# Second cross attention of a two-layer decoder: maxima split in two operations in place, six natural scores instead of seven ahead of the loop

### What does this kernel compute?

```python
q = (x @ Wq + bq).reshape(B, N, NUM_HEADS, HEAD_DIM)
k = (y @ Wk + bk).reshape(B, M, NUM_HEADS, HEAD_DIM)
v = (y @ Wv + bv).reshape(B, M, NUM_HEADS, HEAD_DIM)
scores = jnp.einsum('bnhd,bmhd->bhnm', q, k) * scale
attn = jax.nn.softmax(scores, axis=-1)
out = jnp.einsum('bhnm,bmhd->bnhd', attn, v).reshape(B, N, IMAGE_DIM)
h = jax.nn.relu(out @ W1 + b1)
return h @ W2 + b2
```

### Which lines change?

The intermediate tile `MEH` goes. The high parts are written straight to their place in `NMX` (every 32nd column), after the wait for that buffer, and the rest is computed from there: two operations for each group instead of three. And `ahead` falls from 7 to 6, so every natural score from the seventh on stands two turned blocks later in TensorE's order than before; the places of `e_maxima` and `e_weigh` stay.

```diff
-        MEH = [first.sb(f"e_max_high{i}", NT * JY, f32r) for i in range(2)]
...
-            ahead = JY + 3
+            ahead = JY + 2
...
             def e_split_maxima(g):
                 dve.wait_ge(S["e_max"], maxima_done(JY * g + JY - 1))
-                o.did(V.tensor_copy(MEH[g % 2][:, :], ME[g % 2][:, :]))
                 if g >= 2:
                     dve.wait_ge(S["e_t"], g - 1)
-                o.wait()
                 nm = NMX[g % 2][:, :].rearrange("p (m c) -> p m c", c=BY)
-                whole, high = (b.rearrange("p (m o) -> p m o", o=1) for b in (ME[g % 2][:, :], MEH[g % 2][:, :].bitcast(f32)))
-                V.tensor_copy(nm[:, :, MX:MX + 1], high)
-                V.tensor_tensor(nm[:, :, MX + 1:MX + 2], whole, high, ALU.subtract).then_inc(S["e_max"], 1)
+                whole = ME[g % 2][:, :].rearrange("p (m o) -> p m o", o=1)
+                high = nm[:, :, MX:MX + 1]
+                o.did(V.tensor_copy(high, whole))
+                o.wait()
+                V.tensor_tensor(nm[:, :, MX + 1:MX + 2], whole, high.bitcast(f32), ALU.subtract).then_inc(S["e_max"], 1)
```

More of the change, by code:

```diff
@@ L1658, in e_split_maxima @@
                 dve.wait_ge(S["e_max"], maxima_done(JY * g + JY - 1))
-                o.did(V.tensor_copy(MEH[g % 2][:, :], ME[g % 2][:, :]))
                 if g >= 2:
                     dve.wait_ge(S["e_t"], g - 1)
+                nm = NMX[g % 2][:, :].rearrange("p (m c) -> p m c", c=BY)
+                whole = ME[g % 2][:, :].rearrange("p (m o) -> p m o", o=1)
+                high = nm[:, :, MX:MX + 1]
+                o.did(V.tensor_copy(high, whole))
                 o.wait()
-                nm = NMX[g % 2][:, :].rearrange("p (m c) -> p m c", c=BY)
-                whole, high = (b.rearrange("p (m o) -> p m o", o=1) for b in (ME[g % 2][:, :], MEH[g % 2][:, :].bitcast(f32)))
-                V.tensor_copy(nm[:, :, MX:MX + 1], high)
-                V.tensor_tensor(nm[:, :, MX + 1:MX + 2], whole, high, ALU.subtract).then_inc(S["e_max"], 1)
+                V.tensor_tensor(nm[:, :, MX + 1:MX + 2], whole, high.bitcast(f32), ALU.subtract).then_inc(S["e_max"], 1)
             def e_blocks(g):
```

### What does the profiler show before the change?

The page is one execution under the profiler, slowest core; times in us unless marked ns, Lnnn a source line. Parts: engine busy times, 40 slices in busy tenths (PEclk is TensorE's granted clock), DMA queues, the critical chain, the costliest instruction groups (busy, mean ns, idle before and its releaser), DMA issues.

```text
span 177.0 us, 3337 instructions; the slowest of 8 cores (174.6 to 177.0 us)
## 1 busy us (share of the span) xinstructions
PE 164.1 (93%) x1185; PEld 121.9 (69%) x1185; DVE 109.2 (62%) x306; ACT 101.5 (57%) x245; POOL 77.2 (44%) x145
## 2 busy tenths in 40 slices
PE   6589999999998979999999989999999999999992
PEld 2265967677664647959999656546776646699991
DVE  2527667766614566478954755599898223676675
ACT  3348696666933473656974554745775862573330
POOL 3303666666933349955920212399940000142240
PEclk9999999999999999999999999999999999999999
DMA  5799996940000000000000240000000000000001
GB/s 113 116 394 314 311 315 206 349 135 18 0 4 0 0 0 0 4 0 0 4 0 4 65 187 4 0 0 0 0 0 4 0 4 0 0 4 2 0 0 30
DMA packets 3139, 11.44 MB, mean 65 GB/s; under 512 B 338, under 2 KB 1619, under 8 KB 2356
## 3 DMA queue, kind: packets, MB, share of 16 engines
q1 hardware_dynamic: 3124, 11.24, 20.3%
HBM read 11.11 MB, written 0.13 MB: 64 GB/s over the span
## 4 chain that ended last, share of the span: by engine, by line
PE 65%; ACT 12%; DVE 12%; DMA 4%; issue 3%; SPq 1%; POOL 1%; DVEq 0%; ACTq 0%
PE PP L236 61%; ACT a_probs L1004 5%; DMA a_wqk<-in_wqk 4%; DVE e_max L1652 3%; DVE a_qk_low L1269 2%; DVE a_negmax L1301 2%; PE PP L702 2%; ACT a_qk_high L997 1%; ACT a_probsT L1012 1%; ACT e_probsT L1215 1%; PE PP L539 1%; PE PP L482 1%; DVE pack_start L1470 1%; ACT a_outT L1016 1%; ACT b_values_out L1039 1%
## 5 line engine op out<-in xcount | busy, mean ns | idle before, releaser
L376 POOL TENSOR_TENSOR rstd<-bn_mean_var,minus_half 128x2 f32<-128x2 f32 (+1 forms) x6 | 4.5, 755 | 41.6 <-DVE bn_mean_var L1241 40.9
L236 PE MATMUL PP<-ones_for_clock 128*128 128x512 bf16 x75 | 20.2, 407 | 1.3 <-POOL ones_for_clock L399 1.3
L1215 ACT ACTIVATE e_probsT<-PP 128x512 f32<-128x512 f32 x32 | 17.7, 601 | 6.3 <-PE PP L236 5.4
L1652 DVE TENSOR_REDUCE e_max<-PP 128x2 f32<-128x1024 f32 x16 | 18.8, 1217 | 1.7 <-PE PP L236 1.7
L1004 ACT ACTIVATE a_probs<-PP,a_negmax 128x256 f32<-128x256 f32 x32 | 14.8, 475 | 6.4 <-DVE a_negmax L1301 6.4
L414 POOL TENSOR_SCALAR a_probs<-a_probs,a_recip 128x256 f32<-128x256 f32 x32 | 14.9, 480 | 7.9 <-DVE a_recip L1313 7.7
L1470 DVE SCALAR_TENSOR_TENSOR pack_start<-PP,router,pack_start 128x128 f32<-128x128 f32 x50 | 14.3, 343 | 5.1 <-PE PP L236 5.0
L236 PEld LDWEIGHTS PP<-ones_for_clock 128*128 128x128 bf16 x75 | 7.1, 103 | 10.8 <-issue 4.6
L467 POOL TENSOR_TENSOR hidden<-silu,up 128x256 f32<-128x256 f32 x9 | 6.6, 735 | 14.4 <-ACT silu L1139 14.4
L236 PEld LDWEIGHTS PP<-e_q_with_max,e_k_stacked 128*128 128x128 f32 x64 | 9.5, 188 | 4.7 <-ACT e_probsT L1215 3.6
L1139 ACT ACTIVATE silu<-PP 128x512 f32<-128x512 f32 (+1 forms) x17 | 9.9, 581 | 4.7 <-PE PP L236 4.7
(11 more groups left out here) (266 smaller groups left out, 441.4 us busy)
## 6 DMA issues: line engine op xcount, KB each, us to landing
c_w<-in_w SPq DMA_DIRECT2D x2, 1024.0 KB, 13.4
pack_fw<-in_fw SPq DMA_DIRECT2D x1, 1104.0 KB, 12.0
f_gate<-in_fg SPq DMA_DIRECT2D x1, 1088.0 KB, 14.1
f_up<-in_fu SPq DMA_DIRECT2D x1, 1088.0 KB, 4.9
pack_cw<-in_cw SPq DMA_DIRECT2D x1, 1028.0 KB, 18.1
pack_ew<-in_ew SPq DMA_DIRECT2D x1, 838.0 KB
a_wqk<-in_wqk SPq DMA_DIRECT2D x1, 768.0 KB
pack_aw<-in_aw SPq DMA_DIRECT2D x1, 768.0 KB, 10.3
```

What stands on the lines that cost most here:

```text
L236: return mm_(o, l, r, start=first, stop=last)
L1215: A(PTE[k][:, 2 * j * N:(2 * j + 2) * N], pb(turned_bank(u)), ACT.Exp, scale=1.0 / math.sqrt(EY)).then_inc(S["e_exp"], 1)
L1652: V.tensor_reduce(ME[g % 2][:, :].rearrange("p (t j) -> p t j", j=JY)[:, :, j:j + 1], PP[k % 2][:, :].rearrange("p (t m) -> p t m", m=M), ...
```

### How fast was the old version?

| what | value |
|---|---|
| time, median of 3 runs | 179.87 us (179.44 to 180.58) |
| the profiled execution's own time | 178.84 us |
| its span on the slowest core | 177.0 us |
| spans of the 8 cores | 174.6 to 177.0 us |
| PE busy | 164.1 us (93%), 1185 matmuls |
| DVE busy | 109.2 us (62%) |
| ACT busy | 101.5 us (57%) |
| POOL busy | 77.2 us (44%) |
| chain that ended last, by engine | PE 65%, ACT 12%, DVE 12% |
| DVE e_max L1652 in that chain | 3% |
| DVE e_max L1652, busy in all | 18.8 us, 16 times |

### What happened to the run time?

The kernel now needs 1.8% more time.

The changed kernel took 183.5 us (median of 6 runs, 181.78 to 184.8); the kernel before took 180.59 us over 6 runs. The ratio is 1.0185, 95% interval 1.0134 to 1.0236: slower by 1.3 to 2.4%. (Ratios leave out runs in which one die of four cores was disturbed; 184.8 is such a run.)

A forecast was written before the change was run, and what follows sets the result against it. It took each natural score's place in TensorE's order as the bound, VectorE's maxima nearly keeping pace. `e_maxima` 3.1 us late, early gain included, less 0.8 us coming back, gave about 2.3 us net loss: 182.1 us, range 180.4 to 183.6.

The forecast's parts named there:

- What bounds the stage: Where the change acts, VectorE's row maxima, 1.22 us each, almost keep TensorE's pace, so each natural score's place in TensorE's order matters.
- The gain in front of the loop: Before the loop, a shorter split and one score fewer start turned blocks up to 0.85 us earlier; 0.3 us remains at second `e_maxima`.
- the shorter split: In each of four groups one small copy goes; the remaining copy and subtraction span 0.38 us, saving 0.3 us per split.
- The added waits: In later groups TensorE waits for score, maximum and split: `e_maxima` 1.27 us late, then 3.1 us late in the next group.
- Some of it comes back: During the stalls ScalarE works off its backlog, so TensorE then waits less for it: an estimated 0.8 us returned.
- The clock: No term of the forecast covered a fall of TensorE's granted clock behind the added waits.

### Why the prediction had the right side and too small a size

The main cause: with six natural scores in front instead of seven, and the loop's formula unchanged, every later score stands two turned blocks later in TensorE's order. The last score of a group is then one block ahead of the matmul that needs its maximum, and TensorE idles 1.5 us for VectorE in each of two groups and 0.55 us in another. From the stage's first `e_maxima` to the end of the span a core takes 61.2 us instead of 57.7, and 62.7 us where the clock falls. With only the count put back to seven it takes 57.4 us; with six in front but the later scores back at their places, 57.4 us as well; with the order alone changed and the old split kept, 62.2 us on the cores whose clock did not fall.

- **What bounds the stage: half right.** I said that VectorE's maxima keep almost TensorE's pace, so a score's place decides. The place did decide in the changed kernel, where VectorE idled 7.5 us ahead of its maxima. But before, `e_maxima` waited 0.18 us or nothing inside the loop: TensorE's own order set the pace.
- **The gain in front of the loop: came, and was gone at once.** I forecast turned blocks up to 0.85 us earlier, of which 0.3 us, from the shorter split, would remain at group 1's `e_maxima`. Counted from the start of the stage's first maximum, so that the split in front is included, the first turned block did start 0.80 us earlier (6.34 us instead of 7.14). But the second `e_maxima` came only 0.05 us earlier (10.73 us instead of 10.78). The term was mis-sized: I took 0.38 us for the copy and the subtraction that are left. In front of the loop they span 0.60 us, where the three operations had spanned 0.66, as the subtraction met a GpSimd operation and took 0.30 us instead of the 0.17 us of the later groups. Besides, the eighth score had moved back too, and VectorE idled 0.2 us for it.
- **The added waits: right in kind, short in size.** I built them as score, maximum, split, and put the third and fourth `e_maxima` 1.27 and 3.1 us late. By the same count they came 1.7 and 3.7 us late. 0.25 us of the difference is the gain that failed. The rest is about 0.2 us in each of the two groups: from the score to `e_maxima` it took 2.37 us where I had 2.27, as the hand-overs between engines are in no term, and TensorE reached each score 0.1 us later than I put it.
- **"Some of it comes back" (0.8 us): the step of the sum that failed most.** The idea was that ScalarE works off its backlog and TensorE then waits less for it. From the fourth `e_maxima` to the end only 0.3 to 0.4 us came back. ScalarE had no such backlog: around the second wait of 1.5 us it took the exponentials of two turned blocks (1.30 us) and then idled 1.75 us. Ahead of all its exponentials it idled 8.9 us for TensorE on core 0, whose clock did not fall in the stage, instead of 5.5, and TensorE's weight loads waited no less for it (5.4 us, before 4.9). The program gives the turned blocks two PSUM banks up to that point, so at most two blocks can lie ahead of ScalarE there; whether more banks would bring the time back was not run.
- **The clock: put at nothing, without a reason.** On 3 of 8 cores of the profiled execution the granted clock went from 2.4 to 1.2 GHz behind a 1.5 us wait, which cost 1.5 us more, and the launch ends with its slowest core. With matmuls of no other use put into the waits, none of 8 cores fell in that stage. The Trainium skill, page "TensorE: Matmul & The Clock Gate", section "What's actually happening", says that activity is what releases the throttle; by that rule the traces agree.

So 2.2 us were forecast, and the ratio of 1.0185 is 3.3 us. On a core whose clock did not fall the loss was 3.4 us, counted from the stage's first maximum: 0.25 us for the gain in front, some 0.4 us for the waits and some 0.45 us for the give-back make the difference to the 2.3 us of the sum. In the profiled execution the slowest core lost 5.0 us, 1.5 us of it by the clock; how much of the 3.3 us between the medians is the clock was not separated. The shorter split was right in sign: worth 0.25 us where scores come early, and 1.0 us where it lies on TensorE's path, 0.6 us of which is that the old copy meets GpSimd's operation there.

### What carries over to other kernels?

When a software pipeline's lead is one constant, lowering it moves every later piece and not only the one in front: look for the consumer that stands closest behind each producer in the in-order engine's program, and count the full latency between them. Moving that consumer away helps only until the next thing that the same result releases (a bank, a turn of an output) becomes the wait. And do not book a give-back from another engine's backlog unless the rows show that it has one: here it had two blocks, 1.30 us of work, in a wait of 1.5 us. A short operation's length in one group is no measure for another either, if it can meet GpSimd's work there (0.17 against 0.30 and 0.75 us here).

### What did the runs show of the hardware?

- A single wait of TensorE of 1.5 us, in a stage that is otherwise full, can be followed by the 1.2 GHz level for some 3 to 4 us. It happened on 3 of 8 cores in one execution of the changed kernel, behind waits of the same length on all eight, and on 5 of 8 with the order alone (waits of 1.64 us); which ones fall was not predictable from these traces. With matmuls in the waits it happened on none of 8.
- An 8-column VectorE operation of 0.17 us took 0.69 to 0.75 us when it started 0.01 to 0.06 us behind a GpSimd operation of 0.72 us on 256 columns, on one core of the changed kernel and on all eight in the old split with the new order. Where it started within 0.02 us of GpSimd's, it took 0.17 us on six other cores of the changed kernel. When it met a GpSimd copy of 0.40 us in front of the loop it took 0.30 us, and ended 0.02 us behind it.
- On one chip the granted clock of cores 0 to 3 was 0.81 from about 90 to 105 us in three profiled executions, while that of cores 6 and 7 was 1.00.
